# The causal mask of four units' score maxima: from a masked maximum on VectorE to a product on TensorE

### What does this kernel compute?

```python
xn = layernorm(x)                                   # x: 1 x 1024 x 256
Q = (xn @ Wq.T + bq).reshape(B, S, 16, 16) * scale  # K alike; V without scale
scores = einsum('bqhd,bkhd->bhqk', Q, K)
scores = where(causal, scores, -inf)
attn = softmax(scores)                              # needs the maximum of each row
out = einsum('bhqk,bkhd->bqhd', attn, V) @ Wo.T + bo
probs = softmax(xn @ Wr.T + br);  e = argmax(probs);  p = max(probs)
ffn = ((xn @ A[e].T) @ B[e].T) / 64 * p
x + out + ffn
```

### What was edited?

In units 0 to 3 the tiles on the diagonal get their mask on TensorE. A product of the unit matrix (bf16) with the mask (bf16, `LOW` above the diagonal, 0 elsewhere) is accumulated in the tile's PSUM bank, ahead of the scores where the tile is 128 or 256 columns wide, behind them where it is 384 or 512 wide (there over the last 128 columns alone). VectorE then takes a plain maximum. As a bank holds 512 columns, four heads' tiles of 128 columns, or two heads' of 256, share a bank and one maximum. So each of these units has 11 diagonal tiles in place of 16. Units 4 to 7 keep the masked maximum.

```diff
+    MASK_ON_PE = (0, 1, 2, 3)
...
+                if u not in MASK_ON_PE:
+                    mx_tiles.append((u, qb, range(h, h + 1), HALF * j, w))
+                elif (h + 1) % (HALF // w) == 0:
+                    mx_tiles.append((u, qb, range(h + 1 - HALF // w, h + 1), HALF * j, w))
...
         elif what == "mx":
-            u, w = mx_tiles[k[0]][0], mx_tiles[k[0]][4]
+            u, w = mx_tiles[k[0]][0], len(mx_tiles[k[0]][2]) * mx_tiles[k[0]][4]
...
+            pool.wait_ge(s_causal, 1)
+            nc.gpsimd.tensor_copy(causal_bf[:].rearrange("p a n -> p (a n)"), causal[:, HALF - 2 * P:HALF])\
+              .then_inc(s_causal, 1)
...
+                elif u in MASK_ON_PE:
+                    nc.vector.reduce_max(pm[:, u % 2, 1, h:h + n, b],
+                                         src[:, 0:n * w].rearrange("p (h n) -> p h n", h=n), AX.X).then_inc(mx_taken, 1)
                 else:
                     nc.vector.tensor_tensor_reduce(
...
-                hh = g * G + h
-                nc.tensor.matmul(mx_bank[i % 2][:, 0:w], stack["q"][0:KR, hh, qb * P:(qb + 1) * P],
-                                 stack["k"][0:KR, hh, k0:k0 + w], start=True, stop=True).then_inc(mx_ready, 1)
+                dst = mx_bank[i % 2]
+                on_diagonal = k0 == HALF * j and u in MASK_ON_PE
+                if on_diagonal and i == first_masked:
+                    pe.wait_ge(s_causal, 2)
+
+                if on_diagonal and w == P:
+                    nc.tensor.matmul(dst[:], ident_bf[:], causal_bf[:, 1:2, :].broadcast_to([P, HALF // P, P]),
+                                     start=True, stop=False)
+                elif on_diagonal and w == 2 * P:
+                    nc.tensor.matmul(dst[:], ident_bf[:],
+                                     causal_bf[:].rearrange("p a n -> p (a n)").unsqueeze(1).broadcast_to([P, 2, 2 * P]),
+                                     start=True, stop=False)
+                after = on_diagonal and w > 2 * P
+                for n, h in enumerate(hs):
+                    hh = g * G + h
+                    last = nc.tensor.matmul(dst[:, n * w:(n + 1) * w], stack["q"][0:KR, hh, qb * P:(qb + 1) * P],
+                                            stack["k"][0:KR, hh, k0:k0 + w],
+                                            start=not on_diagonal or after, stop=not after and n == len(hs) - 1)
+                if after:
+                    last = nc.tensor.matmul(dst[:, w - P:w], ident_bf[:], causal_bf[:, 1, :], start=False, stop=True)
+                last.then_inc(mx_ready, 1)
```

More of the change, by code:

```diff
@@ L74, in layer_kernel @@
         for qb in range(HB * j, HB * j + HB):
+            w = P * (qb - HB * j + 1)
             for h in range(G):
                 if j:
-                    mx_tiles.append((u, qb, h, 0, HALF))
-                mx_tiles.append((u, qb, h, HALF * j, P * (qb - HB * j + 1)))
+                    mx_tiles.append((u, qb, range(h, h + 1), 0, HALF))
+                if u not in MASK_ON_PE:
+                    mx_tiles.append((u, qb, range(h, h + 1), HALF * j, w))
+                elif (h + 1) % (HALF // w) == 0:
+                    mx_tiles.append((u, qb, range(h + 1 - HALF // w, h + 1), HALF * j, w))
     mx_end = [max(i for i, t in enumerate(mx_tiles) if t[0] == u) + 1 for u in range(NU)]
@@ L399, in layer_kernel @@
         causal = sb("causal", [P, HALF])
+        causal_bf = sb("causal_bf", [P, 2, P], BF16)
         prio = sb("prio", [P, E])
@@ L897, in maximum @@
             def maximum(i):
-                u, qb, h, k0, w = mx_tiles[i]
+                u, qb, hs, k0, w = mx_tiles[i]
                 j = units[u][1]
+                h, n = hs[0], len(hs)
                 dve.wait_ge(mx_ready, i + 1)
@@ L1211, in weigh @@
                 last.then_inc(pv_done, 1)
+            first_masked = 0 if 0 in MASK_ON_PE else None
             for what, k in pe_jobs:
```

### Where does the old version spend its time?

The page is one execution under the profiler, slowest core; times in us unless marked ns, Lnnn a source line. Parts: engine busy times, 40 slices in busy tenths (PEclk is TensorE's granted clock), DMA queues, the critical chain, the costliest instruction groups (busy, mean ns, idle before and its releaser), DMA issues.

```text
span 216.2 us, 3626 instructions
## 1 busy us (share of the span) xinstructions
PE 195.9 (91%) x1246; PEld 99.5 (46%) x1246; DVE 144.6 (67%) x439; ACT 107.0 (50%) x162; POOL 47.9 (22%) x80
## 2 busy tenths in 40 slices
PE   4997997779699978999999999999999999999983
PEld 1555694344245435544344523443544443565551
DVE  1787348988778896588867878879878880202232
ACT  2446640125656222376558375487332859365930
POOL 8122390502626240000120012100201001223220
PEclk9999999999999996799999999999999999999999
DMA  6794656741323305100000000000000000000112
GB/s 206 220 233 129 195 176 205 227 133 46 123 73 105 123 24 166 29 3 0 0 5 0 2 0 1 4 0 3 0 3 0 6 0 2 0 3 0 49 52 97
DMA packets 17380, 14.27 MB, mean 66 GB/s; under 512 B 4202, under 2 KB 17330, under 8 KB 17362
## 3 DMA queue, kind: packets, MB, share of 16 engines
q1 hardware_dynamic: 17362, 14.05, 21.2%
HBM read 9.71 MB, written 4.19 MB: 64 GB/s over the span
## 4 chain that ended last, share of the span: by engine, by line
PE 73%; DVE 15%; ACT 5%; issue 3%; POOL 2%; POOLq 0%; ACTq 0%; DVEq 0%
PE bank L1209 16%; PE bank L1095 15%; PE st L1188 13%; PE bank L1079 7%; PE bank L981 7%; DVE masked L908 6%; PE st L981 4%; DVE pm L906 3%; PE bank L1102 2%; PE bank L1173 2%; PE bank L987 2%; PE bank L1135 2%; PE st L987 1%; POOL xn_sb L613 1%; DVE rest L831 1%
## 5 line engine op out<-in xcount | busy, mean ns | idle before, releaser
L764 ACT ACTIVATE prob<-st 128x1024 f32<-128x1024 f32 (+3 forms) x96 | 73.7, 811 | 50.2 <-PE st L1188 50.0
L908 DVE CUSTOM_DVE_ANT_0 masked<-bank,causal 128x128 bf16<-128x128 f32 (+3 forms) x128 | 60.1, 485 | 8.1 <-PE bank L1095 6.7
L1095 PE MATMUL bank<-k_stack,q_stack 96*128 96x512 bf16 (+3 forms) x192 | 56.8, 338 | 7.8 <-DVE pm L908 3.9
L906 DVE TENSOR_REDUCE pm<-bank 128x1 f32<-128x512 f32 x64 | 44.1, 688 | 14.9 <-PE bank L1095 14.5
L621 POOL TENSOR_SCALAR_AFFINE_SELECT prob<-prob 128x512 f32<-128x512 f32 x32 | 20.4, 637 | 119.6 <-ACT prob L764 119.6
L1188 PE MATMUL st<-q_stack,k_stack 98*128 98x512 bf16 (+3 forms) x192 | 42.9, 326 | 0.1
L1095 PEld LDWEIGHTS bank<-k_stack,q_stack 96*128 96x128 bf16 x192 | 17.0, 97 | 55.3 <-DVE pm L908 31.9
L1209 PE MATMUL bank<-prob,v_aug 128*32 128x512 f32 (+3 forms) x400 | 40.7, 484 | 0.1
L1188 PEld LDWEIGHTS st<-q_stack,k_stack 98*128 98x128 bf16 x192 | 16.7, 98 | 11.2 <-ACT prob L764 2.2
L1079 PE MATMUL bank<-b_T,hmT 128*128 128x256 f32 x64 | 19.1, 420 | 0.2 <-ACT hmT L662 0.2
L981 PE MATMUL bank<-a_T,xnT 128*128 128x512 f32 x48 | 15.3, 435 | 0.1
(11 more groups left out here) (122 smaller groups left out, 182.1 us busy)
## 6 DMA issues: line engine op xcount, KB each, us to landing
stack_scratch<-parts SPq DMA_DIRECT2D x24, 128.0 KB, 2.2
k_stack<-stack_scratch SPq DMA_DIRECT2D x24, 128.0 KB, 2.6
q_stack<-stack_scratch SPq DMA_DIRECT2D x24, 128.0 KB, 2.7
x_sb<-in_L_attn_X SPq DMA_DIRECT2D x2, 512.0 KB, 4.3
out_dram<-x_sb SPq DMA_DIRECT2D x4, 256.0 KB, 2.1
prob<-in_L_ffn_A SPq DMA_DIRECT2D x1, 512.0 KB, 7.0
prob<-in_L_ffn_B SPq DMA_DIRECT2D x2, 256.0 KB, 7.7
prob<-in_L_attn_Wk SPq DMA_DIRECT2D x1, 256.0 KB, 5.1
```

The source lines that it names most:

```text
L764: nc.scalar.activation(prob[:, s % NP, 2 * hp:2 * hp + 2, 0:w], st[hp][:, :, 0:w], ACT.Exp)\
L906: nc.vector.reduce_max(pm[:, u % 2, 0, h, b:b + 1], src[:, 0:w], AX.X).then_inc(mx_taken, 1)
L908: nc.vector.tensor_tensor_reduce(out=masked[:, i % 2, 0:w], in0=src[:, 0:w], in1=causal[:, HALF - w:HALF], scale=1.0, scalar=LOW, op0=ALU. ...
L1095: nc.tensor.matmul(mx_bank[i % 2][:, 0:w], stack["q"][0:KR, hh, qb * P:(qb + 1) * P], stack["k"][0:KR, hh, k0:k0 + w], start=True, stop=Tr ...
```

### How fast was the old version?

| | before |
|---|---|
| median of 3 runs | 218.08 us |
| profiled execution's own time | 217.95 us |
| its span in the profile | 216.2 us |
| TensorE matmuls busy | 195.9 us (91%) |
| VectorE busy | 144.6 us (67%) |
| ScalarE busy | 107.0 us (50%) |
| GpSimd busy | 47.9 us (22%) |
| chain that ended last | TensorE 73%, VectorE 15%, ScalarE 5% |

### What happened to the run time?

The edit cost 1.9% of the run time.

The changed kernel takes 223.63 us (median of 4 runs, 222.1 to 224.76) against 218.42 us for the kernel before (217.99 to 219.92): a ratio of 1.0192, 95% interval 1.0133 to 1.025 (the two medians alone give 1.024). It is slower by 4 to 5 us, outside the range that was given. The profiled execution took 223.96 us, with a span of 222.2 us (216.2 before).

What follows compares the result with a forecast made beforehand. VectorE was taken to bound the first four units' maxima from 40 to 60 us, with TensorE nearly full from 60 to 80; 5.5 (products) - 5 (idle time) - 2 (low clock) = -1.5 us gave 216.6 us, range 213.4 to 220.0.

Steps and rivals of the forecast that it cites:

- The limit changes hands between VectorE and TensorE from 35 to 100 us: First four units' maxima: VectorE busier from 40 to 60 us, TensorE nearly full to 80, then idling 1.7 us at clock 0.83.
- The strongest way to a slower kernel: TensorE, full from 60 us, pays every product, regains 3 us idle, low clock stays: about 220.6 us; slower by over 0.5%: 0.27.
- VectorE saves 8.2 us: Maxima of the first four units: fewer, plain maxima without the 83 ns read save 2.05 us a unit, 8.2 in four.
- TensorE pays 5.5 us for the products: Mask products in the first four units: 2560 columns a unit, 4.3 us in four, 5.5 with unit-matrix loads.
- TensorE wins back 5 us of idle time: Beside the maxima TensorE idles 4.2 us in 40 to 60, 0.4 in 60 to 80, 1.7 in 80 to 100; 5 return.
- About 2 of the 3.4 us of the low clock come back: From 80 to 100 us, clock 0.83 costs some 3.4 us; shorter waits and more columns return about 2.
- The sum, 1.5 us less: Whole kernel: 5.5 us of products added, 5 of idle time and 2 of low clock regained: -1.5 us, so 216.6 us.

### Why was the prediction wrong?

The main cause of the slower kernel is a wait in the DMA queue that the change's new order of work brought, not the mask products. SyncE, which issues the DMAs, stood 7.2 us at the store of the fourth unit's maximum rows, while the copies of the last part of the queries into the query stack, whose data were there, were due behind it. TensorE stood still for 5.8 us for that stack, which the first maximum tile of the fifth unit reads, and then ran 5.6 us at a granted clock of 0.55. With those copies put ahead of the store, and nothing else changed, the kernel took 214.61 us in place of 223.63, against 217.93 for the kernel before beside it. With the mask products left out and the order as it is, it still took 221.07 us and waited the same 5.8 us.

The DMA page of the Trainium skill ("DMA: Bandwidth & Descriptors", section "Anatomy of one DMA — SWDGE (gpsimd) path") says that a wait on a semaphore is carried out by the sequencer that issues the DMA, before it sends it off, and not by the DMA engines. The trace agrees for SyncE's issues: in those 7.2 us it issued nothing.

Point by point:

- *The limit changes hands between VectorE and TensorE from 35 to 100 us.* This held, but it ended too early. The prediction looked at no stretch behind 100 us, though in the kernel before the fourth unit's maxima run to 106.5 us, and named neither SyncE's order nor the model that lays out all the orders. This is the step that failed: it took the order of work as given and counted durations, where the change alters the list from which five engines' programs are written. So a wait of TensorE for a transfer stood at nothing in its sum, without a reason; it measured 5.8 us, with some 2.5 us of low clock behind it. The strongest way to a slower kernel that it named, a full TensorE paying for every product with the low clock left in place, is not what happened: the low clock that the kernel before has from 80 to 100 us went, and a new one came at 106 us.
- *VectorE saves 8.2 us.* The durations of these instructions do sum to some 8.2 us less, but VectorE's busy time fell from 144.6 to 140.7 us, by 3.9. The 83 ns read of the accumulator was counted as time of its own; it runs inside its neighbours. Four rows of VectorE's timeline in the kernel before (start, us, engine, line, what):

```profile
52.02 0.69 DVE L908 CUSTOM_DVE_ANT_0 masked<-bank,causal 128x512 bf16<-128x512 f32 x1
52.64 0.08 DVE L908 DVE_READ_ACCUMULATOR2_ANT pm<- 128x1 f32 x1
52.64 0.69 DVE L908 CUSTOM_DVE_ANT_0 masked<-bank,causal 128x512 bf16<-128x512 f32 x1
53.25 0.08 DVE L908 DVE_READ_ACCUMULATOR2_ANT pm<- 128x1 f32 x1
```

  Masked maxima of 512 columns start 0.61 to 0.62 us apart, read included, though the rows give 0.69 + 0.08. Plain maxima of 512 columns are no closer than 0.60; two of them in the changed kernel:

```profile
74.18 1.28 DVE L916 TENSOR_REDUCE pm<-bank 128x1 f32<-128x512 f32 x2
```

  So the eight wide tiles of a unit gained next to nothing from losing the read while maxima followed each other.
- *TensorE pays 5.5 us for the products.* As work this was about right or somewhat high: between two kernels with the copies ahead of the store, with the products and without, TensorE's busy time differs by 3.9 us, or an estimated 5.3 with a stretch of low clock of the latter reckoned out. In time they cost 214.61 - 212.76 = 1.85 us, as part of the work fell into time that TensorE would have idled.
- *TensorE wins back 5 us of idle time.* From 40 to 100 us it idled 2.75 us in place of 6.31, so 3.56 came back.
- *About 2 of the 3.4 us of the low clock come back.* The 3.4 us took 0.17 of all 20 us, idle time included. The stretches of the kernel before that have the low clock (start and end, length, TensorE's busy time first, granted clock third from the end):

```profile
80.00:84.00 4.00, 2.52 (x14) 1.41 (x13) 3.51 (x11) 0.58 (x1) 1.52 (x2) 0.82 0.30 98
84.00:88.00 4.00, 3.80 (x11) 2.37 (x10) 1.53 (x5) 0.59 (x1) 0.00 (x0) 0.50 0.54 166
88.00:92.00 4.00, 4.00 (x23) 1.91 (x23) 2.34 (x8) 1.84 (x2) 0.00 (x0) 0.83 0.00 0
```

  Over TensorE's busy time that is 0.18 x 2.52 + 0.50 x 3.80 + 0.17 x 4.00 = 3.0 us. All of it came back from 80 to 100 us, in the changed kernel too, but the wait at 100 us brought a loss of 2.5 us behind it.
- *The sum, 1.5 us less.* With the copies put ahead of the store, and so the wait taken away, the change gains 217.93 - 214.61 = 3.3 us. The accounting by the profiles: the span fell from 216.2 to 213.7 us; TensorE's idle time fell from 216.2 - 195.9 = 20.3 to 17.0 us, and its busy time rose by 0.8 us, as some 3.0 us of low clock went and so an estimated 3.8 us of work came. So 3.8 - 3.3 - 3.0 = -2.5 us stands where the prediction had 5.5 - 5 - 2: its products and its idle time were both put some 1.7 us too high, and these two errors cancelled by luck.

The order of the store and the copies is shown by the run that turned it round. That the postponed filling is what changed that order follows from the program that lays it out; no run held that filling in its place.

### What carries over to other kernels?

Where orders of work are laid out by a model when the kernel is built, a change of one tile's length is a change of every engine's program: compare the order of DMA issues before and after, and look for a store that waits for fresh results ahead of copies whose data are there. A queue that issues in order should get each copy as soon as what it reads is written, not at the point where someone happens to need it. Time saved can also bring the next stage up to its data sooner, so look for the next transfer that an earlier start will meet: here TensorE came to the fifth unit's first tile at 100.6 us, and in the kernel before at 106.1.

### What did the runs show of the hardware?

- A single wait of 5.8 us on TensorE, in a kernel that keeps it over 90% busy, was followed by 5.6 us at a granted clock of 0.55; without the products, where the wait came earlier, the stretches from 100 to 108 us show 0.56 and 0.58. With the wait gone the mean granted clock of the profiled execution rose from 0.981 to 0.999. So the wait cost, by this estimate (0.45 x 5.6 = 2.5 us), about half as much again as its length. One long wait is not the only way there: in the kernel before, where no single wait of TensorE from 76 to 88 us is over 0.9 us, the clock was 0.50 from 84 to 88 us, behind 4 us in which TensorE was busy for 2.52.
- The accumulator read of 83 ns behind a masked maximum costs VectorE no time of its own while maxima follow each other: starts 0.61 to 0.62 us apart for 512 columns, and 0.21 to 0.22 us for 128 columns, though a row gives 0.28.
- The plain maximum takes 690 ns for four groups of 128 columns, 688 for two of 256 and 687 for one of 512, but 551 for one of 384 (means of L918 in the changed kernel): it goes by the columns read, not by how many results they make.
